# Final stage of an attention and adapter kernel: fp32 products replaced by fp32r products of split operands

## The chip, the cores and the metric

The kernel runs on one core of a Trainium2 chip. The metric is the device time of one execution in microseconds (us), from three runs. Engines: PE is TensorE's matmul, PEld its weight load, DVE is VectorE, ACT is ScalarE, POOL is GpSimd, SP is SyncE.

## The reference, cut to what matters

The input x has 64 sequences of 32 tokens with 512 features. Four residual layers follow one another; the last three are what the change touches:

```python
x = x + attention(x)                       # 32 query heads, paged cache, output projection Wo
x = x + (x @ W1.T + b1 + (x @ A1[i].T) @ B1[i].T)       # i: one adapter of rank 16 per sequence
x = x + (x @ B2[j].T) @ A2[j].T                         # no base weight, scaling 1
x = x + (x @ W3.T + b3 + 2 * (x @ A3[k]) @ B3[k])       # adapter per sequence, rank 16
```

## The kernel before

Three stages run one after the other: `project` (queries, keys, values), `attend`, and `finish`, which is from about 1760 us to the end. All that changes is in `finish`.

`finish` goes over 16 tiles of 128 tokens (four sequences). For each it multiplies the attention output by Wo: 32 heads of 128 features, in eight chunks of four heads (`project_chunk`, L1275), each head as three fp32r products high x high, low x high, high x low with 512 moving columns. An operand is split by a cast to fp32r on ACT (high part) and a subtraction on DVE (low part). Weights are split once, in tiles 0 and 1; the chunks of o are split as they come (`split_high` L1153, `split_low` L1207).

In between the chunks of tile t, every engine runs the `chain` of tile t - 1, the three adapter layers, at fixed slots: `TURN_SLOT` behind chunks 0, 2, 5, `HIDDEN_SLOT` behind chunks 1, 3, 6, `END_SLOT` behind chunks 1, 4, 6. What is before:

- Turn (L1292): PE transposes the tile's x, four blocks of 128, into bank 2, in fp32. ACT copies it to `xT` in fp32 (L1167), and for layers 0 and 2, which have a base weight, casts it to `xTh` (L1169); DVE makes `xTl` (L1216).
- Hidden product (L1302): the gathered down rows (`downT`, four adapters of rank 16, 64 columns, fp32) are loaded as weights and `xT` streams with 128 columns, four products in fp32. DVE masks the result so that each token keeps its own adapter's ranks (L1224). Base products follow for layers 0 and 2: 12 fp32r products of 512 columns (L1311).
- End (L1317): one fp32 product of `hidden` with the gathered up rows, 512 columns. Row 64 of `hidden` is all ones and row 64 of `up` holds the bias. DVE adds the result to x (L1236).

An fp32 product stands as two rows in the profile, an fp32r product as one. GpSimd gathers down and up rows of the adapters per tile (L1136, L1140), for each layer after the end of the same layer of the tile before. SP issues all other loads. The order on every engine is that of the code; waits are on semaphores. `x1_ready` counts the additions of attention to x (L1256), `x_ready` those of the layers. The last tile's chain has no chunks to run beside.

Of the kernel before, what the change touches and what calls it, by code (L numbers as in the profile page):

```python
# [24 lines left out]
P = 128  # L25
# [933 lines left out]
def finish(nc, ps, a, scratch, out):  # L959


    with ExitStack() as ctx:
# [21 lines left out]
        xT = sb("xT", [P, KT, P])  # L984
        xTh = sb("xTh", [P, KT, P], F32R)
        xTl = sb("xTl", [P, KT, P], F32R)
        down = sb("down", [P, 3, BPT, KT * RANK])
        downT = sb("downT", [P, KT, G])
        up = sb("up", [P, 3, HID])
        hidden = sb("hidden", [P, P])  # L990
        own = sb("own", [G, P])
        ident = sb("ident", [P, P])
        up_adapter = sb("up_adapter", [G, 3, TILES], I32)
        rank_row = sb("rank_row", [G, 1])
        up_row = sb("up_row", [G, 3, TILES], I32)
        up_now = sb("up_now", [G, 2, 3], I32)
        down_adapter = sb("down_adapter", [P, 3, BATCH], I32)
        partition = sb("partition", [P, 1])
        down_row = sb("down_row", [P, 3, BATCH], I32)
# [6 lines left out]
        bias_loaded = sem("bias_loaded")  # L1006
        zeroed = sem("zeroed")
        pool_passed = sem("pool_passed")
        ident_ready = sem("ident_ready")
        own_ready = sem("own_ready")  # L1010
# [8 lines left out]
        x1_ready = sem("x1_ready")  # L1019
        x_turned = sem("x_turned")  # L1020
        xT_ready = sem("xT_ready")
        xTh_ready = sem("xTh_ready")
        xTl_ready = sem("xTl_ready")
        downT_ready = sem("downT_ready")
        hidden_done = sem("hidden_done")
        hidden_ready = sem("hidden_ready")
        layer_done = sem("layer_done")
# [29 lines left out]
        HAS_BASE = {0: 0, 2: 1}  # L1057
        block = ctx.enter_context(nc.Block())
# [22 lines left out]
        def _(sp):  # L1081
# [3 lines left out]
            def tile(t, par):  # L1085
                for c in range(CHUNKS):
                    for p in loads_of(t, c):
# [10 lines left out]
                if is_number(t, 0):  # L1098
                    sp.wait_ge(zeroed, 4)
                    for layer, name in ((0, "bias1"), (2, "bias3")):  # L1100
                        sp.dma_start(up[G:G + 1, layer, :], a[name]).then_inc(bias_loaded, 16)
                else:
                    put(t - 1)
# [10 lines left out]
        def _(pool):  # L1114
            pool.dma_start(up_adapter[:, :, :], a["adapter_by_tile"]).then_inc(consts_loaded, 16)
            pool.dma_start(down_adapter[:, :, :], a["adapter_all"]).then_inc(consts_loaded, 16)
# [6 lines left out]
            def gather(t, par):  # L1123
# [8 lines left out]
                for layer in range(3):  # L1132

                    wait_all(pool, pool_passed, (layer_done, 3 * (t - 1) + layer + 1))
                    for seq in range(BPT):
                        pool.indirect_dma_start(  # L1136
                            down[:, layer, seq, :], None, a[f"down{layer + 1}"],
# [3 lines left out]
                        up[0:G, layer, :], None, a[f"up{layer + 1}"],  # L1141
# [6 lines left out]
        def _(act):  # L1148
# [7 lines left out]
            def chain(t, c):  # L1156
                if c in TURN_SLOT:
                    k = 3 * t + TURN_SLOT[c]
                    turned = ps[:, 2, :].rearrange("i (k r) -> i k r", k=KT)

                    wait(act, layer_done, k)
                    act.wait_ge(adapters_loaded[TURN_SLOT[c]], 16 * GATHERS * (t + 1))
                    act.copy(downT[:, :, :].rearrange("i k (b r) -> i b k r", b=BPT),
                             down[:, TURN_SLOT[c], :, :].rearrange("i b (k r) -> i b k r", k=KT))\
                       .then_inc(downT_ready, 1)
                    act.wait_ge(x_turned, k + 1)
                    act.copy(xT[:, :, :], turned).then_inc(xT_ready, 1)  # L1167
                    if TURN_SLOT[c] in HAS_BASE:
                        act.copy(xTh[:, :, :], turned).then_inc(xTh_ready, 1)  # L1169

            def tile(t, par):
                for c in range(CHUNKS):
# [7 lines left out]
                    if not is_number(t, 0):  # L1180
                        chain(t - 1, c)

            split_high(0, 0)
            over_tiles(act, tile)
            for c in range(CHUNKS):
                chain(TILES - 1, c)

        @block.vector
        def _(dve):
            def set_up():  # L1190

                dve.memset(up[G:P, :, :], 0.0).then_inc(zeroed, 1)  # L1192
                dve.memset(hidden[G:P, :], 0.0).then_inc(zeroed, 1)
                dve.memset(hidden[0:G, :], 0.0).then_inc(zeroed, 1)
                dve.wait_ge(zeroed, 3)
                dve.memset(hidden[G:G + 1, :], 1.0).then_inc(zeroed, 1)
                dve.wait_ge(consts_loaded, 64)
                dve.tensor_scalar(up_row[:, :, :], up_adapter[:, :, :], float(RANK), rank_row[:, 0:1],
                                  ALU.mult, ALU.add).then_inc(row_ready, 1)
                dve.tensor_scalar(down_row[:, :, :], down_adapter[:, :, :], float(P), partition[:, 0:1],  # L1200
# [11 lines left out]
            def chain(t, c):  # L1212
                if c in TURN_SLOT and TURN_SLOT[c] in HAS_BASE:
                    k = 3 * t + TURN_SLOT[c]
                    dve.wait_ge(xTh_ready, 2 * t + HAS_BASE[TURN_SLOT[c]] + 1)
                    dve.tensor_tensor(xTl[:, :, :], ps[:, 2, :].rearrange("i (k r) -> i k r", k=KT),  # L1216
# [204 lines left out]
```

## Time and profile before

| | before |
|---|---|
| median of 3 runs | 2359.49 us (2359.24 to 2362.74) |
| the profiled execution | 2359.61 us |
| its span, first to last instruction | 2357.8 us |
| PE busy, share of the span | 2302.3 us, 98% |
| DVE, ACT, POOL busy | 1741.2, 1646.3, 838.8 us |
| mean granted clock | 0.992 |

A group's row gives the mean length of an instruction, a timeline's row its start and how long it (or several merged ones, "x4") took. Matmuls are pipelined: a row's length holds more than the time after which the next one can start, so costs on PE are read from starts. A bracket at a row's end is idle time before it, and what ended it.

### The profile page before, as it was taken

To read this page: it belongs to the slowest core of one execution; us is meant where nothing else is said; L and a number is where in the kernel's file an instruction comes from. 1 tells how busy PE (TensorE), PEld (TensorE's weight loads), DVE (VectorE), ACT (ScalarE), POOL (GpSimd) and SP (SyncE) were. 2 spreads that over 40 slices of the span, in tenths; PEclk is the share of its full clock that TensorE was granted. 3 is DMA by queue.
4 is the path that set the end of the run, shared out by engine and by line. 5 is a ranking of instruction groups with operands and counts; after the bars stand their busy time and mean duration, and the time that the engine had idled before them with its cause. 6 is when DMAs were issued, how large, how long until landed. Compare 5 with 4: busy or idle time off the path is not lost. (4 is left out here: it accounts for less than half of the span.)

```text
span 2357.8 us, 53963 instructions
## 1 busy us (share of the span) xinstructions
PE 2302.3 (98%) x15264; PEld 2075.9 (88%) x15264; DVE 1741.2 (74%) x3870; ACT 1646.3 (70%) x4614; POOL 838.8 (36%) x819
## 2 busy tenths in 40 slices
PE   8999999997999999999999999999988999999998
PEld 7888888887999999999999999999975777777776
DVE  5799999957998999999999999999966222222222
ACT  4888888846998999999999999999975222222222
POOL 1233333213332333333333333333314444444443
PEclk9999999998999999999999999999999999999999
DMA  5345444348998888889888888888857333333332
GB/s 201 91 136 142 117 116 134 112 141 288 351 323 292 290 296 292 298 295 294 293 288 295 294 299 297 290 293 289 298 166 238 96 98 98 98 93 102 93 94 63
DMA packets 422143, 494.26 MB, mean 210 GB/s; under 512 B 39557, under 2 KB 342709, under 8 KB 419640
## 3 DMA queue, kind: packets, MB, share of 16 engines
q1 hardware_dynamic: 376312, 346.16, 44.9%
q0 software_dynamic: 45760, 147.31, 19.3%
q8 instruction: 25, 0.41, 0.1%
q14 instruction: 46, 0.38, 0.1%
HBM read 289.90 MB, written 88.08 MB: 160 GB/s over the span
## 5 line engine op out<-in xcount | busy, mean ns | idle before, releaser
L924 PE MATMUL banks<-a_probsT,a_v 128*128 128x128 f32 x4096 | 543.3, 276 | 6.0 <-ACT a_probsT L786 4.7
L924 PEld LDWEIGHTS banks<-a_probsT,a_v 128*128 128x128 f32 x4096 | 499.6, 193 | 6.5 <-issue 4.9
L837 DVE CUSTOM_DVE_ANT_0 a_scores<-banks,a_mask 128x544 f32<-128x544 f32 x512 | 369.8, 722 | 82.7 <-PE banks L886 59.2
L733 POOL DMA_INDIRECT a_v<-in_v_rows,a_vrow_now x248 | 259.6, 1047 | 409.9 <-PE banks L924 351.7
L779 ACT ACTIVATE a_probs<-a_scores,a_nmax 128x544 f32<-128x544 f32 x512 | 387.3, 756 | 6.7 <-DVE a_nmax L837 4.6
L786 ACT COPY a_probsT<-banks 128x512 f32<-128x512 f32 x512 | 301.0, 588 | 115.1 <-PE banks L900 112.8
L884 PE MATMUL banks<-a_kqhi 128*128 128x272 f32 x1024 | 340.6, 333 | 7.2 <-DVE a_kqlo L827 7.2
L543 PE MATMUL banks<-p_wh,p_xh 128*128 128x512 f32 x768 | 300.0, 391 | 7.6 <-DVE p_wl L400 7.6
L900 PE MATMUL banks<-e_ident,a_probs 128*128 128x128 f32 x2048 | 307.2, 273 | 0.1
L1136 POOL DMA_INDIRECT f_down<-in_down,f_down_now x192 | 217.0, 1130 | 244.6 <-PE banks L1317 199.2
L543 PE MATMUL banks<-p_wh,p_xl 128*128 128x512 f32 x768 | 299.7, 390 | 0.0
L543 PE MATMUL banks<-p_wl,p_xh 128*128 128x512 f32 x768 | 299.7, 390 | 0.0
L886 PE MATMUL banks<-a_kqhi,a_kqlo 128*128 128x272 f32 x1024 | 297.9, 291 | 0.0
L885 PE MATMUL banks<-a_kqlo,a_kqhi 128*128 128x272 f32 x1024 | 296.4, 289 | 0.0
L308 POOL TENSOR_TENSOR p_rinv<-p_mean_sq,p_minus_half 128x8 f32<-128x8 f32 x80 | 134.7, 1684 | 352.3 <-DVE p_mean_sq L460 352.3
L739 POOL TENSOR_SCALAR a_mask<-e_key_pos,a_seqlen_now 128x544 f32<-128x544 f32 x62 | 134.1, 2164 | 353.4 <-DVE a_nmax L837 353.4
L1275 PE MATMUL banks<-f_woh,f_oh 128*128 128x512 f32 x512 | 227.8, 445 | 21.7 <-DVE f_wol L1243 19.2
L851 DVE TENSOR_SCALAR a_probs<-a_probs,a_rsum 128x512 f32<-128x512 f32 x512 | 247.5, 483 | 0.0
L900 PEld LDWEIGHTS banks<-e_ident,a_probs 128*128 128x128 f32 x2048 | 244.2, 140 | 0.4 <-DVE a_probs L851 0.3
L1153 ACT CAST f_oh<-f_o_raw 128x512 fp32r<-128x512 f32 x128 | 79.7, 622 | 213.3 <-PE banks L1275 206.8
L350 ACT ACTIVATE p_xstage<-banks 128x128 f32<-128x128 f32 x640 | 174.1, 320 | 77.9 <-PE banks L543 76.5
L827 DVE TENSOR_TENSOR a_kqlo<-a_kqraw,a_kqhi 128x672 fp32r<-128x672 f32 x256 | 217.8, 851 | 8.6 <-ACT a_kqhi L770 8.6
(124 smaller groups left out, 4823.1 us busy)
## 6 DMA issues: line engine op xcount, KB each, us to landing
a_kqraw<-a_kcache SPq DMA_DIRECT2D x448, 128.0 KB
e_first_keys<-a_kcache SPq DMA_DIRECT2D x432, 128.0 KB
q_scratch<-p_xstage SPq DMA_DIRECT2D x128, 256.0 KB, 2.8
o_scratch<-a_oT SPq DMA_DIRECT2D x128, 256.0 KB, 5.6
f_o_raw<-o_scratch SPq DMA_DIRECT2D x128, 256.0 KB
e_first_keys<-q_scratch SPq DMA_DIRECT2D x32, 512.0 KB
a_kqraw<-q_scratch SPq DMA_DIRECT2D x32, 512.0 KB
p_wraw<-in_w_all SPq DMA_DIRECT2D x11, 1024.0 KB, 5.6
```

The source lines that it names most:

```text
L543: last = pe.matmul(ps[:, n % BANKS, :], x_part[:, t // X_TILES, kt, cols], w_part[:, c, kt, :], start=(kt == 0 and x_part is xh and w_part ...
L733: pool.indirect_dma_start(v[:, par, j, :], None, a["v_rows"], bass.IndirectOffsetOnAxis(ap=rows[:, j:j + 1], axis=0)).then_inc(v_loaded[pa ...
L779: act.activation(probs[:, n % SLOTS, :], scores[:, par, :], ACT.Exp, bias=nmax[:, par:par + 1], scale=-1.0, accum_out=sums[:, n % 4:n % 4 ...
L786: act.copy(probsT[:, par, :, :].rearrange("k j q -> k (j q)"), ps[:, turn_bank(n), :])\
L837: dve.tensor_tensor_reduce(scores[:, par, :].rearrange("q (a k) -> q a k", a=2), ps[:, 2 * par:2 * par + 2, 0:HALF_KEYS], mask[:, (n // HK ...
L851: dve.tensor_scalar(probs[:, n % SLOTS, 0:CACHED], probs[:, n % SLOTS, 0:CACHED], rsum[:, n % 4:n % 4 + 1], None, ALU.mult).then_inc(probs ...
L884: pe.matmul(out, kqhi[:, slot, q_cols], kqhi[:, slot, keys], start=True, stop=False)
L885: pe.matmul(out, kqhi[:, slot, q_cols], kqlo[:, slot, keys], start=False, stop=False)
L886: last = pe.matmul(out, kqlo[:, slot, q_cols], kqhi[:, slot, keys], start=False, stop=True)
L900: last = pe.transpose(ps[:, turn_bank(n), P * j:P * j + P], probs[:, n % SLOTS, P * j:P * j + P], ident[:, :])
L924: last = pe.matmul(ps[:, OUT_BANK + half, P * place:P * place + P], v[:, b_par, j, D * (n % HK):D * (n % HK) + D], probsT[:, par, j, :], s ...
L1275: last = pe.matmul(ps[:, par, :], o_part[:, c % 2, h, :], w_part[:, QUARTER * c + h, :], start=(c == 0 and h == 0 and o_part is oh and w_p ...
```

## The change

Only fp32r products are left in the final stage. ACT and DVE split x before the turn, into `xh` and `xl` as rows; PE turns both by fp32r products with an fp32r identity (`identr`) as the moving operand, into banks 2 and 3; ACT and DVE copy them back into the same tiles. The gathered down rows are split into the two halves of `downT` (high and low side by side, 128 columns), the hidden product runs over both for `xh` and `xl` and gives 128 rows of `hidden`. `hidden` and up are split too, and the end is three products. `own` has its mask twice, and up is gathered for 128 rows. The bias is added by DVE to x before the end (`biased`); it is loaded into two stages that the weights no longer need. The buffers of gathered rows are now two, taken in turn, in place of one for each layer.

```diff
@@ SyncE
+                    if is_number(t, 1) and c == 1:
+                        sp.wait_ge(w_lo_ready, HQ + KT)
+                        sp.dma_start(bias(0), a["bias1"]).then_inc(bias_loaded[0], 16)
...
@@ GpSimd
-                    wait_all(pool, pool_passed, (layer_done, 3 * (t - 1) + layer + 1))
+                    wait_all(pool, pool_passed, (down_lo_ready, 3 * t + layer - 1), (up_lo_ready, 3 * t + layer - 1))
@@ ScalarE
-            def chain(t, c):
+            def chain(t, par, c):
                 if c in TURN_SLOT:
...
+                    act.copy(xh_rows, x_now[:, layer % 2, :]).then_inc(x_hi_ready, 1)
+                    act.wait_ge(adapters_loaded[layer], 16 * GATHERS * (t + 1))
+                    wait(act, hidden_done, k)
+                    act.copy(downT[:, :, 0, :].rearrange("i k (b r) -> i b k r", b=BPT),
+                             down[:, slot(par, layer), :, :].rearrange("i b (k r) -> i b k r", k=KT))\
+                       .then_inc(down_hi_ready, 1)
                     wait(act, layer_done, k)
...
+                    act.copy(uph[:, :], up[:, slot(par, layer), :]).then_inc(up_hi_ready, 1)
                     act.wait_ge(x_turned, k + 1)
-                    act.copy(xT[:, :, :], turned).then_inc(xT_ready, 1)
-                    if TURN_SLOT[c] in HAS_BASE:
-                        act.copy(xTh[:, :, :], turned).then_inc(xTh_ready, 1)
+                    act.copy(xh[:, :, :], by_kt(ps[:, HI_BANK, :])).then_inc(xT_hi_ready, 1)
+                if c in HIDDEN_SLOT:
+                    k = 3 * t + HIDDEN_SLOT[c]
+                    act.wait_ge(hidden_ready, k + 1)
+                    wait(act, layer_done, k)
+                    act.copy(hidden_h[:, :], hidden[:, :]).then_inc(hidden_hi_ready, 1)
@@ VectorE
-                dve.memset(up[G:P, :, :], 0.0).then_inc(zeroed, 1)
-                dve.memset(hidden[G:P, :], 0.0).then_inc(zeroed, 1)
-                dve.memset(hidden[0:G, :], 0.0).then_inc(zeroed, 1)
-                dve.wait_ge(zeroed, 3)
-                dve.memset(hidden[G:G + 1, :], 1.0).then_inc(zeroed, 1)
...
+                    dve.wait_ge(x_hi_ready, k + 1)
+                    dve.tensor_tensor(xl_rows, x_now[:, layer % 2, :], xh_rows.bitcast(F32), ALU.subtract)\
+                       .then_inc(x_lo_ready, 1)
...
+                    dve.wait_ge(up_hi_ready, k + 1)
+                    dve.tensor_tensor(upl[:, :], up[:, slot(par, layer), :], uph[:, :].bitcast(F32), ALU.subtract)\
+                       .then_inc(up_lo_ready, 1)
+                    dve.wait_ge(x_turned, k + 1)
+                    dve.tensor_copy(xl[:, :, :], by_kt(ps[:, LO_BANK, :])).then_inc(xT_lo_ready, 1)
...
+                    dve.tensor_tensor(hidden_l[:, :], hidden[:, :], hidden_h[:, :].bitcast(F32), ALU.subtract)\
+                       .then_inc(hidden_lo_ready, 1)
+                    if layer in HAS_BASE:
...
+                        dve.tensor_tensor(x_now[:, 1, :], x_now[:, 0, :], bias(base), ALU.add).then_inc(biased, 1)
@@ TensorE
-                        last = pe.transpose(ps[:, 2, P * kt:P * kt + P],
-                                            x_now[:, layer % 2, P * kt:P * kt + P], ident[:, :])
+                    pe.wait_ge(x_lo_ready, k + 1)
+                    wait(pe, xT_hi_ready, k)
+                    wait(pe, xT_lo_ready, k)
+                    for x_part, bank in ((xh, HI_BANK), (xl, LO_BANK)):
+                        for kt in range(KT):
+                            last = pe.matmul(ps[:, bank, P * kt:P * kt + P], x_part[:, kt, :], identr[:, :],
+                                             start=True, stop=True)
...
-                        last = pe.matmul(ps[0:G, 4, 0:P], downT[:, kt, :], xT[:, kt, :],
-                                         start=(kt == 0), stop=(kt == KT - 1))
+                        for x_part in (xh, xl):
+                            last = pe.matmul(ps[:, HIDDEN_BANK, 0:P], downT[:, kt, :, :].rearrange("i a g -> i (a g)"),
+                                             x_part[:, kt, :], start=(kt == 0 and x_part is xh),
+                                             stop=(kt == KT - 1 and x_part is xl))
...
-                    pe.matmul(ps[:, 5 + layer, :], hidden[:, :], up[:, layer, :],
-                              start=(layer not in HAS_BASE), stop=True).then_inc(layer_done, 1)
+                    for h_part, u_part in ((hidden_h, uph), (hidden_l, uph), (hidden_h, upl)):
+                        last = pe.matmul(ps[:, 5 + layer, :], h_part[:, :], u_part[:, :],
```

On PE, the hidden product of layer 0 and what follows, in tile 1 (names are moving operand, then loaded weights; f_ is the stage). Before:

```order
L1275 MATMUL banks<-f_wol,f_oh 128x512
L1302 MATMUL banks<-f_xT,f_downT 64x128 x4
L1311 MATMUL banks<-f_bwh,f_xTh 128x512
L1311 MATMUL banks<-f_bwh,f_xTl 128x512
L1311 MATMUL banks<-f_bwl,f_xTh 128x512
```

After, the same place (the pair of L1349 stands four times):

```order
L1324 MATMUL banks<-f_wol,f_oh 128x512
L1349 MATMUL banks<-f_xh,f_downT 128x128
L1349 MATMUL banks<-f_xl,f_downT 128x128
...
L1358 MATMUL banks<-f_bwh,f_xh 128x512
L1358 MATMUL banks<-f_bwh,f_xl 128x512
```

Four fp32 products became eight fp32r ones; around them nothing moved. On VectorE, tile 1 from the splits of the base weight of layer 0 to those of layer 2. Before:

```order
L1243 TENSOR_TENSOR f_bwl<-f_stage,f_bwh 128x512 x4
L1207 TENSOR_TENSOR f_ol<-f_o_raw,f_oh 128x512
L1216 TENSOR_TENSOR f_xTl<-banks,f_xTh 128x512
L1207 TENSOR_TENSOR f_ol<-f_o_raw,f_oh 128x512
L1224 SCALAR_TENSOR_TENSOR f_hidden<-banks,f_own 64x128
L1236 TENSOR_TENSOR f_x_now<-f_x_now,banks 128x512
L1243 TENSOR_TENSOR f_bwl<-f_stage,f_bwh 128x512 x4
```

After, from the first of the operations of the turn to the split of o for chunk 3 and the next turn:

```order
L1248 TENSOR_TENSOR f_xl<-f_x_now,f_xh 128x512
L1251 TENSOR_TENSOR f_downT<-f_down,f_downT 128x4x4x16
L1256 TENSOR_TENSOR f_upl<-f_up,f_uph 128x512
L1259 CAST f_xl<-banks 128x512
L1238 TENSOR_TENSOR f_ol<-f_o_raw,f_oh 128x512
L1265 SCALAR_TENSOR_TENSOR f_hidden<-banks,f_own 128x128
L1269 TENSOR_TENSOR f_hidden_l<-f_hidden,f_hidden_h 128x128
L1276 TENSOR_TENSOR f_x_now<-f_x_now,f_stage 128x512
L1285 TENSOR_TENSOR f_x_now<-f_x_now,banks 128x512
L1292 TENSOR_TENSOR f_bwl<-f_stage,f_bwh 128x512 x4
L1238 TENSOR_TENSOR f_ol<-f_o_raw,f_oh 128x512
L1248 TENSOR_TENSOR f_xl<-f_x_now,f_xh 128x512
```

The subtraction that PE's turn waits for (L1248) is new and stands behind the split of o of its slot, in tile 1 also behind the four splits of `bwl`.

## Rows read from the trace of the kernel before

**Rows 1.** Windows: stretch; busy us (count) of PE, PEld, DVE, ACT, POOL; clock, DMA, GB/s.

```profile
1978.00:2013.00 35.00, 35.00 (x163) 27.08 (x162) 9.77 (x18) 8.51 (x16) 16.59 (x18) 1.00 0.31 97
```

**Rows 2.** Groups by line and shape, 1760 to 2360 us: count, busy, mean ns, idle.

```profile
L1275 PEld LDWEIGHTS banks<-f_woh,f_ol 128*128 128x128 f32 x512 | 98.0, 191 | 27.8 <-issue 10.8
...
L1207 DVE TENSOR_TENSOR f_ol<-f_o_raw,f_oh 128x512 fp32r<-128x512 f32 x128 | 87.5, 683 | 52.8 <-ACT f_oh L1153 52.8
L1153 ACT CAST f_oh<-f_o_raw 128x512 fp32r<-128x512 f32 x128 | 79.7, 622 | 213.3 <-PE banks L1275 206.8 <-DMA f_o_raw<-o_scratch 6.5
...
L1302 PEld LDWEIGHTS banks<-f_xT,f_downT 128*64 128x64 f32 x384 | 40.6, 137 | 18.6 <-issue 15.9 <-ACT f_xT L1167 2.7
```

**Rows 3.** Timeline of PE, one tile: start, length to the last end (us), instruction.

```profile
1986.88 0.60 PE L1292 MATMUL banks<-f_ident,f_x_now 128*128 128x128 f32 x4
...
1989.86 0.39 PE L1275 MATMUL banks<-f_wol,f_oh 128*128 128x512 f32 x1
1990.18 1.09 PE L1302 MATMUL banks<-f_xT,f_downT 128*64 128x128 f32 x8
...
1991.54 0.40 PE L1311 MATMUL banks<-f_bwh,f_xTl 128*128 128x512 f32 x1
...
1994.05 1.02 PE L1317 MATMUL banks<-f_up,f_hidden 128*128 128x512 f32 x2
...
1995.14 0.40 PE L1275 MATMUL banks<-f_woh,f_ol 128*128 128x512 f32 x1
...
2016.95 0.40 PE L1275 MATMUL banks<-f_wol,f_oh 128*128 128x512 f32 x1
...
2021.74 0.39 PE L1275 MATMUL banks<-f_wol,f_oh 128*128 128x512 f32 x1
2021.97 0.60 PE L1292 MATMUL banks<-f_ident,f_x_now 128*128 128x128 f32 x4
```

**Rows 4.** Timeline of PEld behind the turn in rows 3: start, length.

```profile
1987.21 0.19 PEld L1275 LDWEIGHTS banks<-f_woh,f_oh 128*128 128x128 f32 x1
1987.32 0.19 PEld L1275 LDWEIGHTS banks<-f_woh,f_ol 128*128 128x128 f32 x1
```

**Rows 5.** Timeline of PE in the attention stage, products with 272 moving columns.

```profile
1002.68 0.29 PE L885 MATMUL banks<-a_kqlo,a_kqhi 128*128 128x272 f32 x1
...
1003.18 0.29 PE L886 MATMUL banks<-a_kqhi,a_kqlo 128*128 128x272 f32 x1
```

**Rows 6.** Chain that ended last, tiles 0 and 1: start, us, what.

```profile
1774.79 1.34 DVE f_up L1192
...
1819.56 2.40 DVE f_bwl L1243 x4
1821.96 0.61 DVE f_ol L1207
```

**Rows 7.** Timeline of PE in tile 1: two waits for VectorE.

```profile
1810.92 0.50 PE L1275 MATMUL banks<-f_woh,f_oh 128*128 128x512 f32 x1 [1.68 <-DVE f_ol L1207]
...
1822.62 0.50 PE L1275 MATMUL banks<-f_woh,f_oh 128*128 128x512 f32 x1 [0.65 <-DVE f_ol L1207]
```

**Rows 8.** Chain that ended last, the last tile's tail, with layers 0 to 2.

```profile
2335.21 0.70 DVE f_x_now L1256
...
2341.58 0.87 PE banks L1317 x2
...
2342.57 0.70 DVE f_x_now L1236
...
2343.32 0.67 PE banks L1292 x4
...
2345.77 0.29 DVE f_hidden L1224
...
2347.34 0.70 DVE f_x_now L1236
...
2354.68 0.69 DVE f_x_now L1236
```

More of the change, by code:

```diff
@@ L983, in finish @@
         x_now = sb("x_now", [P, 2, HID])
[L984 to L989, printed above, removed]
-        hidden = sb("hidden", [P, P])
[L991 to L997, printed above, removed]
+        xh = sb("xh", [P, KT, P], F32R)
+        xl = sb("xl", [P, KT, P], F32R)
+        down = sb("down", [P, 2, BPT, KT * RANK])
+        downT = sb("downT", [P, KT, 2, G], F32R)
+        up = sb("up", [P, 2, HID])
+        uph = sb("uph", [P, HID], F32R)
+        upl = sb("upl", [P, HID], F32R)
+        hidden = sb("hidden", [P, P])
+        hidden_h = sb("hidden_h", [P, P], F32R)
+        hidden_l = sb("hidden_l", [P, P], F32R)
+        own = sb("own", [P, P])
+        ident = hidden
+        identr = sb("identr", [P, P], F32R)
+        up_row = sb("up_row", [P, 3, TILES], I32)
+        rank_row = sb("rank_row", [P, 1])
+        up_now = sb("up_now", [P, 2, 3], I32)
+        down_row = sb("down_row", [P, 3, BATCH], I32)
         partition = sb("partition", [P, 1])
-        down_row = sb("down_row", [P, 3, BATCH], I32)
         down_now = sb("down_now", [P, 2, 3, BPT], I32)
@@ L1057, in finish, with by_kt, slot, bias @@
         HAS_BASE = {0: 0, 2: 1}
+        BIAS_STAGE = [(HQ + KT - 1) % STAGES, (HQ + KT) % STAGES]
+        HI_BANK, LO_BANK, HIDDEN_BANK = 2, 3, 4
+        xh_rows, xl_rows = (part[:, :, :].rearrange("q k c -> q (k c)") for part in (xh, xl))
+        def by_kt(turned):
+            return turned.rearrange("i (k q) -> i k q", k=KT)
+        def slot(par, layer):
+            return (par + layer) % 2
+        def bias(base):
+            return stage[:, BIAS_STAGE[base], :]
         block = ctx.enter_context(nc.Block())
@@ L1097, in tile @@
                         sp.dma_start(x_in[:, :], a["x"][bass.ds(P * t, P), :]).then_inc(x_loaded, 16)
[L1098 to L1102, printed above, removed]
+                if not is_number(t, 0):
                     put(t - 1)
@@ L1180, in tile @@
                     if not is_number(t, 0):
-                        chain(t - 1, c)
+                        chain(t - 1, 1 - par, c)
+            act.wait_ge(ident_ready, 2)
+            act.copy(identr[:, :], ident[:, :]).then_inc(identr_ready, 1)
             split_high(0, 0)
@@ L1185, in _ @@
             for c in range(CHUNKS):
-                chain(TILES - 1, c)
+                chain(TILES - 1, 1, c)
         @block.vector
@@ L1307, in chain @@
                         wait(pe, x_ready, k - 2)
-                        pe.wait_ge(xTl_ready, 2 * t + base + 1)
                         for kt in range(KT):
-                            for x_part, w_part in ((xTh, bwh), (xTl, bwh), (xTh, bwl)):
+                            for x_part, w_part in ((xh, bwh), (xl, bwh), (xh, bwl)):
                                 pe.matmul(ps[:, 5 + layer, :], x_part[:, kt, :], w_part[:, base, kt, :],
-                                          start=(kt == 0 and x_part is xTh and w_part is bwh), stop=False)
+                                          start=(kt == 0 and x_part is xh and w_part is bwh), stop=False)
                 if c in END_SLOT:
@@ L1315, in chain @@
                     k = 3 * t + layer
-                    pe.wait_ge(hidden_ready, k + 1)
-                    pe.matmul(ps[:, 5 + layer, :], hidden[:, :], up[:, layer, :],
-                              start=(layer not in HAS_BASE), stop=True).then_inc(layer_done, 1)
+                    pe.wait_ge(up_lo_ready, k + 1)
+                    pe.wait_ge(hidden_lo_ready, k + 1)
+                    for h_part, u_part in ((hidden_h, uph), (hidden_l, uph), (hidden_h, upl)):
+                        last = pe.matmul(ps[:, 5 + layer, :], h_part[:, :], u_part[:, :],
+                                         start=(layer not in HAS_BASE and h_part is hidden_h and u_part is uph),
+                                         stop=(u_part is upl))
+                    last.then_inc(layer_done, 1)
             def tile(t, par):
```

116 lines of the change are left out of this document (62 added, 54 removed).

## Prediction

> **What bounds the kernel now.** I read the table of windows first, then the PE timeline of one tile, then the chain that ended last, at the two ends of the final stage where PE does wait. The change touches only that stage, some 600 of the 2357.8 us. In a window of 35 us PE is busy for 35.00 us at a granted clock of 1.00 (2.4 GHz), VectorE for 9.77, ScalarE for 8.51, GpSimd for 16.59, and the DMA share is 0.31 [rows 1]. So in the middle tiles the time is a sum over PE's queue, and whatever the other engines get is free until PE has to wait for it. One tile lasts from one turn of layer 0 to the next: 1986.88 to 2021.97, 35.09 us [rows 3]. An fp32r product with 512 moving columns follows the one before after 0.228 us (21 steps from 2016.95 to 2021.74, 4.79 us) [rows 3]. A tile has 120 of them that stay, 27.4 us; the other 7.7 us are the three turns, three hidden products and three ends of layers that the change rewrites. The profiled run took 2359.61 us, the median is 2359.49: the same, so the sum is made against 2359.6.
>
> **A turn.** Today: four transposes from 1986.88; the next 512-column product has the array from 1987.32, when the load behind it starts [rows 3, 4]. That is 0.44 us, 0.11 each. After: eight fp32r products with 128 moving columns, each with a load of 128 columns. No such product is in this trace, and this is the price on which all hangs. Its load: behind the transposes a load of 128 fp32r columns starts at 1987.21, and the next starts at 1987.32, as a load starts when the product before it begins. So 0.11 us is the least time between such products if their streams are shorter. That this is the load agrees with the lengths in the groups: 191 ns for 128 columns, 137 for 64 [rows 2], 54 ns for 64 columns, 0.107 for 128. Its stream: 512 columns take 0.228 us and 272 take 0.125 (four steps from 1002.68 to 1003.18) [rows 5], 0.43 ns per column, so 0.063 for 128. The load is the longer one, and I take p = 0.11 us. Bounds: 0.107 below; above 0.125, the spacing at 272 columns, since a shorter product should not cost more unless it is made in another way (a rival). Eight of them: 0.88, a turn costs +0.44.
>
> **A hidden product.** Today from 1989.86 to 1991.54, less the two ordinary steps of 0.228: 1.22 us for eight rows of 64 loaded columns [rows 3]. There are gaps on both sides: the row starts 0.09 after the array is free, and the load of the product behind it isn't made ahead. After: eight fp32r products on the full 128 columns, like their neighbours: 0.88, that is -0.34.
>
> **The end of a layer.** Today from 1994.05 to 1995.14 less one step: 0.86 us for an fp32 product of 512 columns. After: three fp32r products, 3 x 0.228 = 0.68: -0.18.
>
> **Middle tiles.** 3 x (0.44 - 0.34 - 0.18) = -0.24 us, and a few 0.01 us more where products behind an fp32 one are now slower: -0.27. Over 15 windows: -4 us. With p = 0.107 it would be -6, with 0.125 about +7 (48 products a tile).
>
> **What is added beside PE.** Per layer ScalarE gets a cast of the rows of x, one of up and a small one of hidden, VectorE two subtractions of 512 columns, one of 256, one of hidden, a copy and for two layers the bias; ScalarE comes to some 12 us of 35 and VectorE to some 20. That is cover enough; what counts is the order. The turn used to need one VectorE addition after the end of the layer before. Now it needs addition, ScalarE cast, VectorE subtraction: 0.39 for the last product to leave (the length of any such row) + 0.12 (from 2341.58 + 0.87 to 2342.57) + 0.70 + 0.04 + 0.62 + 0.02 + 0.69 + 0.05 = 2.63 us [rows 2, 8]. VectorE's subtraction for a chunk of o, which stands between, runs while ScalarE casts. In that time PE has the twelve products of a chunk, 12 x 0.228 = 2.74 us. So the turn is just ready, with 0.1 us to spare. I count no wait, but this cover is thin, and it is a rival. The splits of down and up lie behind it and are wanted a chunk later (3.6 us). GpSimd's gathers now wait for the split of the layer two before, where they waited for the end of the layer three before; each must be there some 20 us later, and its five issues take about 6 us. The wider gather of up (128 rows for 64) lies there too.
>
> **First tiles.** VectorE's four memsets in tile 0 go; the first alone takes 1.34 on the chain that ended last [rows 6], with the rest near 2 us, but the loads of the weights behind them are near what DMA moves: between 0 and -2, I take -1. In tile 1 PE waits twice for VectorE, 1.68 and 0.65 us [rows 7]. The first turn lies today in front of the first wait; now VectorE makes the low rows of x only after the subtraction that the wait is for, so 0.6 us of subtraction and a turn of 0.99 come behind it: +1.6. At layer 1 VectorE has the four splits of bwl and one of o in its queue until 1822.57 [rows 6]; the turn must wait for these and for its own subtraction, and costs another +1.6 less the gains so far, 0.5: +1.1. The bias load that goes ahead of four weight loads on SP's queue makes those later, yet ScalarE reaches them later too. Tiles 0 and 1: +1.7.
>
> **Tail.** Behind the last chunk nothing covers the last tile's three layers. From addition to addition they take 7.36, 4.77 and 7.34 us today [rows 8]. After, counted from the start of an addition: 0.70 + 0.04 + 0.62 + 0.02 + 0.69 + 0.04 = 2.11 to the turn; its results at 3.16 (0.67 for four today [rows 8], 0.11 for each of four more, less 0.06 for the shorter last one); VectorE's copy of the low part at 3.87; hidden products, 0.04 + 0.11 + 8 x 0.11, so base products stream from 4.9; twelve of these and the three of the end, 15 x 0.228, then 0.16 and 0.12 to the next addition: 8.6. That is +1.25 for layers 0 and 2. The splitting of hidden is over by 6.0 and hides behind the base products. Layer 1 has none: hidden's results at 5.0, then mask (0.29 [rows 8]), cast and subtraction, taken as 0.28 each, with handovers to 5.96; the end 0.11 + 0.46 + 0.39, and 0.12: 7.04, +2.3. Together +4.8.
>
> Sum: -4 + 1.7 + 4.8 = +2.5 us, 2362 us.
>
> **Rivals.** (1) Four passes. The row shows one pass at 512 and 272 columns and says nothing at 128; if the array took 128 columns in four passes as it does plain fp32, each would stream like 512 columns, 0.228 us. Price: 768 products (48 x 16) x 0.118 = +90: 2452 us. It decides as soon as a product's stream takes longer than its load; over 0.113 us the kernel is slower by more than 4.7 us. For it: no fp32r product below 272 columns is in the trace. Against: each is one instruction in the program, where plain fp32 has two rows of two passes. (2) Turns that wait, or p towards 0.125: 0.1 us in each of 45 turns is 4.5 us, and 15 ns on each product is 11 us: 2366 to 2376. For it: 0.1 us to spare in a sum of eight terms; against: each term is from a row. (3) Loads that are made further ahead, so that the stream counts: 768 x (0.063 - 0.11) = -36: 2326. Against it speaks that each load in the trace starts only when the product before begins [rows 4]. The Trainium skill (TensorE: Matmul & The Clock Gate, Back-to-back issue gap) gives about 81 ns for a sustained load and product of 128 columns; by that page's figure an estimate would be 48 x 16 x 29 ns = 22 us less, 2340. The row at 1987.21 disagrees with it for this type, with 0.11 us. (4) The small gains win: p at 0.107, memsets worth 2 us, no loss in tile 1, a tail of +3.5: 2359.6 - 6 - 2 + 3.5 = 2355, and a little under that with the roundings of p. Against it: VectorE's queue in tile 1 is in the code.
>
> **How the numbers follow.** A measurement of this kernel tells about 0.2%, 4.7 us, from no change. My forecast as worked, within that: 0.46. Rival 2: 0.28. Rival 1: 0.15. Rival 3: 0.05. Rival 4: 0.06. Faster 0.11, same 0.46, slower 0.43. Rivals 1 and 3 are left out of the range: 2353 to 2377.
>
> **What would show it.** In the timeline of PE the turn as eight products from first to next in 0.88 us (1.8 if rival 1, 0.5 if rival 3); hidden products 0.88, ends 0.68, a tile 34.8 us. PE's idle time before the turn near zero, else rival 2. In tile 1 two waits, now before the turns; 24.2 us from addition to addition in the tail for 19.5. The forecast is wrong above all if p isn't 0.11.

## The result, and the profile after

| | before | after |
|---|---|---|
| median | 2359.93 us (2359.24 to 2362.74, 4 runs) | 2377.97 us (2376.32 to 2380.39, 4 runs) |
| ratio after / before | | 1.0071, 95% interval 1.0059 to 1.0083 |
| the profiled execution, its span | 2359.61, 2357.8 us | 2376.32, 2374.5 us |
| PE, DVE, ACT busy | 2302.3, 1741.2, 1646.3 us | 2310.6, 1867.2, 1692.4 us |
| mean granted clock | 0.992 | 0.986 |

The kernel is slower by 18 us, 0.7%, where +2.5 us was predicted: 2362 us, with a range of 2353 to 2377. The spans differ by 16.7 us, and these can be cut at the same events in both traces, with each layer-0 turn as a mark (a period is the time from one layer-0 turn to the next, that is one tile):

| stretch | before | after | difference | predicted |
|---|---|---|---|---|
| start to the first gather of the final stage | 1760.27 | 1762.27 | +2.0 | 0 |
| from there to the second layer-0 turn (tiles 0 and 1) | 86.29 | 88.70 | +2.4 | +1.7 |
| 13 periods of the middle | 456.05 | 454.27 | -1.8 | -3.5 |
| last period, up to the addition that opens the tail | 32.60 | 32.87 | +0.3 | -0.3 |
| tail, from that addition to the last one | 19.47 | 33.28 | +13.8 | +4.8 |
| last addition to the end | 3.12 | 3.12 | 0 | 0 |

Five sixths of the loss is the tail. I go through the stretches in the order of the prediction. First the middle: the window of one tile after, against [rows 1] (same columns: stretch; busy us and count of PE, PEld, DVE, ACT, POOL; clock, DMA share, GB/s).

```profile
1991.00:2026.00 35.00, 35.00 (x180) 29.64 (x179) 17.93 (x33) 11.37 (x23) 15.20 (x17) 1.00 0.37 109
```

PE is still busy throughout, at full clock. VectorE has gone from 9.77 to 17.93 us of work and ScalarE from 8.51 to 11.37, and neither makes PE wait. The timeline of PE of the kernel after shows a turn, a hidden product and an end, where [rows 3] showed the old ones (start, length, instruction):

```profile
2047.20 0.56 PE L1337 MATMUL banks<-f_identr,f_xh 128*128 128x128 f32 x4
2047.59 0.61 PE L1337 MATMUL banks<-f_identr,f_xl 128*128 128x128 f32 x4
2048.04 0.45 PE L1324 MATMUL banks<-f_woh,f_oh 128*128 128x512 f32 x1
2048.33 0.40 PE L1324 MATMUL banks<-f_woh,f_ol 128*128 128x512 f32 x1
...
2050.93 0.28 PE L1349 MATMUL banks<-f_xl,f_downT 128*128 128x128 f32 x1
...
2051.71 0.45 PE L1358 MATMUL banks<-f_bwh,f_xh 128*128 128x512 f32 x1
...
2054.54 0.39 PE L1366 MATMUL banks<-f_uph,f_hidden_h 128*128 128x512 f32 x1
...
2055.22 0.39 PE L1324 MATMUL banks<-f_woh,f_oh 128*128 128x512 f32 x1
```

From 2050.93 to 2051.71 are seven steps, 0.111 us each: the price p of the prediction. The turn's eight products take 0.84 us (2047.20 to 2048.04), and the product behind is followed after 0.29 us in place of 0.228, 0.90 in all. The end is 0.68 us. Periods are 34.91 to 34.99 us, 34.95 in the mean; they were 35.07 to 35.09.

In tile 1 the timeline of PE of the kernel after, against [rows 7]:

```profile
1812.41 0.88 PE L1337 MATMUL banks<-f_identr,f_xh 128*128 128x128 f32 x4 [2.79 <-DVE f_xl L1248]
...
1813.94 0.73 PE L1324 MATMUL banks<-f_woh,f_oh 128*128 128x512 f32 x1
...
1814.90 0.63 PE L1324 MATMUL banks<-f_wol,f_oh 128*128 128x512 f32 x1
1815.33 0.63 PE L1324 MATMUL banks<-f_woh,f_oh 128*128 128x512 f32 x1
...
1817.77 0.22 PE L1349 MATMUL banks<-f_xh,f_downT 128*128 128x128 f32 x1
```

The turn now stands behind VectorE's subtraction, as predicted, and PE is idle for 2.79 us in one piece. What was not predicted stands behind it: a product of 512 columns takes 0.43 us (1814.90 to 1815.33) in place of 0.228. The window of the kernel after gives the reason in its clock column:

```profile
1812.00:1816.00 4.00, 3.59 (x13) 3.20 (x14) 2.66 (x5) 1.48 (x3) 1.61 (x2) 0.59 0.94 274
```

The granted clock is 0.59 on average from 1812 to 1816 (0.50, that is 1.2 GHz, in most of it); the window of before with the same bounds has 1.00. The same thing fills the tail. The chain that ended last, kernel after, against [rows 8] (start, us, what):

```profile
2338.10 0.70 DVE f_x_now L1305
...
2339.47 0.70 DVE f_xl L1248
...
2340.22 1.12 PE banks L1337 x8
...
2342.31 1.94 PE banks L1349 x8
2344.25 4.88 PE banks L1358 x12
...
2349.86 0.70 DVE f_x_now L1285
...
2359.66 0.70 DVE f_x_now L1285
...
2371.38 0.69 DVE f_x_now L1285
```

The first steps are nearly as predicted: 2.12 us from the addition to the turn (2.11 in the prediction), and a turn of 1.12, from its start to its results (1.05). Then the eight hidden products take 1.94 us, where the same row at full clock has 1.08 (experiment 1), and twelve base products 4.88, where 2.7 was counted. From addition to addition it is 11.76, 9.80 and 11.72 us; predicted were 8.6, 7.04 and 8.6. The clock column of two windows, and PE's idle time ahead of the first turn of the tail:

```profile
2340.00:2345.00 5.00, 3.80 (x18) 3.50 (x19) 2.14 (x6) 1.15 (x3) 2.50 (x3) 0.68 0.06 16
...
2355.00:2360.00 5.00, 3.50 (x11) 2.52 (x11) 0.92 (x3) 0.30 (x1) 0.00 (x0) 0.50 0.00 0
```

```profile
2340.22 0.66 PE L1337 MATMUL banks<-f_identr,f_xh 128*128 128x128 f32 x4 [2.59 <-DVE f_xl L1248]
```

From 2340 to 2370 the clock is between 0.50 and 0.70 in every window of 5 us. The tail of before has a clock of 1.00 in every window of 5 us from 2335 to 2355. The first turn and one window of it, in the kernel before:

```profile
2335.95 0.66 PE L1292 MATMUL banks<-f_ident,f_x_now 128*128 128x128 f32 x4 [0.84 <-DVE f_x_now L1256]
```

```profile
2340.00:2345.00 5.00, 3.44 (x16) 2.10 (x16) 0.69 (x1) 0.99 (x2) 0.00 (x0) 1.00 0.04 14
```

There PE was idle for 0.84 us before the turn, 0.67 after it and 0.22 more after the hidden product; now it is 2.59 and 0.98.

### The profile page after: what moved, and what is told of

Same layout as the page of the kernel before. It is cut to its first block and busy times, and to the rows that moved or that the text cites. A ratio compares the mean times of both kernels' runs of the same rounds, so it can differ in the third digit from the quotient of the medians.

```text
span 2374.5 us, 54873 instructions
## 1 busy us (share of the span) xinstructions
PE 2310.6 (97%) x15504; PEld 2123.2 (89%) x15504; DVE 1867.2 (79%) x4106; ACT 1692.4 (71%) x4727; POOL 812.6 (34%) x819
## 5 line engine op out<-in xcount | busy, mean ns | idle before, releaser
L1160 POOL DMA_INDIRECT f_down<-in_down,f_down_now x192 | 187.3, 975 | 273.4 <-DVE f_upl L1256 227.2
L1324 PE MATMUL banks<-f_woh,f_oh 128*128 128x512 f32 x512 | 207.8, 406 | 18.7 <-DVE f_wol L1292 18.6
L827 DVE TENSOR_TENSOR a_kqlo<-e_first_keys,a_kqhi 128x672 fp32r<-128x672 f32 x256 | 218.0, 852 | 0.0
```

What stands on the lines that cost most here:

```text
L827: dve.tensor_tensor(kqlo[:, n % RING, :].rearrange("d (j s) -> d j s", s=PSIZE), kqraw[par][:, :, n % HK, :], kqhi[:, n % RING, :].bitcast ...
L1324: last = pe.matmul(ps[:, par, :], o_part[:, c % 2, h, :], w_part[:, QUARTER * c + h, :], start=(c == 0 and h == 0 and o_part is oh and w_p ...
```

## The experiments

Theory C: the tail's excess over the prediction is the clock, which falls because PE is idle for longer ahead of each turn. Its rival: the tail's new steps are long in themselves. For the middle, the question was what sets p (load, stream or passes) and how the three edits share the small gain; for tile 1, whether the order on VectorE is the loss. The medians of before in these runs were 2361.0 to 2362.2 us.

**1. Spare products in the tail.** The kernel after, with products on data that is there in PE's idle time, in the last tile alone: nine of 512 columns ahead of a turn, three ahead of a hidden product, four ahead of the end of layer 1. Nothing reads their result.

```diff
+            def fill(count):
+                for _ in range(count):
+                    pe.matmul(ps[:, 0, :], woh[:, 0, 0:P], woh[:, 0, :], start=True, stop=True)
...
+                    if tail:
+                        fill(9)
                     pe.wait_ge(x_lo_ready, k + 1)
...
+                    if tail:
+                        fill(3)
                     pe.wait_ge(down_lo_ready, k + 1)
...
+                    if tail and layer == 1:
+                        fill(4)
                     pe.wait_ge(up_lo_ready, k + 1)
```

> The changed kernel, with spare fp32r products of 512 columns on TensorE in the last tile's chain, ahead of each wait (9 before a turn, 3 before a hidden product, 4 before the end of layer 1); they write a bank that nobody reads. Theory C: the tail (first turn of the last tile to the end of the span, 34.3 us after the change, 21.9 before) holds some 8 us that are only the clock at 1.2 GHz; with TensorE kept busy its products take their full-clock times, the tail is 26 to 28 us and the time near 2371. Rival W: the tail is long by handovers and waits alone; spare products then change nothing or cost a us or two: 2378 to 2380.

Measured: 2368.97 us (7 runs), ratio to before 1.0029 (1.0017 to 1.0040), where the kernel after had 1.0071. The chain that ended last, and a window, of this kernel:

```profile
2337.25 0.70 DVE f_x_now L1305
...
2341.47 1.08 PE banks L1357 x8
2342.55 2.80 PE banks L1366 x12
...
2346.06 0.70 DVE f_x_now L1285
...
2353.46 0.70 DVE f_x_now L1285
...
2362.29 0.69 DVE f_x_now L1285
```

```profile
2345.00:2350.00 5.00, 4.88 (x25) 3.59 (x23) 2.98 (x5) 2.04 (x4) 1.89 (x2) 1.00 0.22 66
```

The same operations, with up to 16 spare products in a layer, take 25.04 us from first to last addition, in place of 33.28: 8.2 us less. It is all on PE. Summed over the rows of the two chains the turns differ by 1.75 us, the hidden products by 2.59, the base products by 3.26 and the ends by 0.70, 8.3 together; on VectorE and ScalarE nothing differs. So theory C holds for 8.2 of the tail's 13.8 us. What is left is 8.81, 7.40 and 8.83 us from addition to addition, +5.6 over before, for +4.8 predicted (8.6, 7.04 and 8.6).

**2. The same idle time in the kernel before.** Ahead of each turn of the last tile ScalarE copies x and VectorE subtracts the copy, into a buffer that nobody reads, and PE waits for it. The products are those of before.

```diff
+                    act.copy(stage[:, 0, :], x_now[:, layer % 2, :]).then_inc(gap_hi_ready, 1)
...
+                    dve.tensor_tensor(stage[:, 1, :], x_now[:, layer % 2, :], stage[:, 0, :], ALU.subtract)\
+                       .then_inc(gap_lo_ready, 1)
...
+                if c in TURN_SLOT:
+                    pe.wait_ge(gap_lo_ready, TURN_SLOT[c] + 1)
                 chain(TILES - 1, c)
```

> The kernel before, with one thing added: in the last tile's chain ahead of each turn a cast on ScalarE and a subtraction on VectorE of 512 columns, whose results nobody reads, and TensorE waits for them. Theory C: the longer idle of TensorE ahead of the first turn (about 2.6 us in place of 1.3) lets the clock fall to 1.2 GHz and the time rises by the three pairs, 3 x 1.33 = 4 us, and by another 3 to 8: 2367 to 2372. Rival W: 4 us alone, 2364, at full clock.

Measured: 2373.12 us (4 runs), ratio 1.0045 (1.0028 to 1.0062). PE is idle for 2.21 to 2.25 us ahead of each turn, where I had expected 2.6. The chain that ended last, of this kernel:

```profile
2339.85 0.70 DVE f_x_now L1266
...
2343.76 1.97 PE banks L1317 x8
2345.73 4.40 PE banks L1326 x12
...
2351.13 0.70 DVE f_x_now L1246
...
2357.27 0.70 DVE f_x_now L1246
...
2368.33 0.69 DVE f_x_now L1246
```

From first to last addition it is 28.48 us, 9.0 more than before. In layer 1 the clock is back at 1.00 (from 2350 to 2355), though PE was idle for 2.25 us ahead of that turn as well:

```profile
2353.24 0.66 PE L1307 MATMUL banks<-f_ident,f_x_now 128*128 128x128 f32 x4 [2.25 <-DVE f_stage L1274]
```

That layer grew from 4.77 to 6.14 us, by 1.37: the price of the wait alone. Layers 0 and 2 grew by 3.9 and 3.7, of which 2.5 and 2.4 are the clock (the rows of layer 0 show 1.97 for eight hidden products that took 1.10, and 4.40 for twelve base products that took 2.99). So in the old kernel too, with no fp32r turn in it, a wait that costs 4.1 us on the chain costs another 4.9 us in clock. Theory C is shown from the other side, with its cost in two layers of three. Some 4 us of this kernel's span are a late start of the final stage (1764.49), of which more below.

**3 and 4. Turn products with half of the load, or half of the stream.** In the kernel after, for all tiles. In the first the turn covers only half of the tokens, in the second only half of the features of each block; the rest is left out.

```diff
-  pe.matmul(ps[:, bank, P * kt:P * kt + P], x_part[:, kt, :], identr[:, :],
+  pe.matmul(ps[0:P // 2, bank, P * kt:P * kt + P], x_part[:, kt, 0:P // 2], identr[:, :],
```

```diff
-  pe.matmul(ps[:, bank, P * kt:P * kt + P], x_part[:, kt, :], identr[:, :],
+  pe.matmul(ps[:, bank, P * kt:P * kt + P // 2], x_part[:, kt, :], identr[:, 0:P // 2],
```

> The changed kernel, but each of the eight products of a turn loads 64 columns in place of 128 (half of the tokens are left out, the rest of the chain runs on stale rows). If the load sets the 0.11 us of such a product, it goes to about 0.065 and a tile loses 24 x 0.045 = 1.1 us (34.94 to 33.9), the kernel 16 to 17 us. If the stream sets it, a tile stays at 34.94.

> The changed kernel, but each product of a turn moves 64 columns of the identity in place of 128 (half of each block of the turned x is left out and stale). If the load sets the 0.11 us, nothing changes: a tile of 34.94. If the stream sets it, a tile loses 1.1 us.

Measured, one run each: 2357.25 and 2372.82 us. In the traces a period of the middle is 33.81 us with half of the load (-1.14 against 34.95) and 34.86 to 34.89 with half of the stream (-0.07). I go by the periods, as the times of single runs also hold the scatter in the start of the stage (see below). The turn in the timelines of PE, first with half of the load, then with half of the stream:

```profile
1929.29 0.40 PE L1337 MATMUL banks<-f_identr,f_xh 128*64 128x128 f32 x4
...
1929.77 0.45 PE L1324 MATMUL banks<-f_woh,f_oh 128*128 128x512 f32 x1
```

```profile
1927.84 0.53 PE L1337 MATMUL banks<-f_identr,f_xh 128*128 128x64 f32 x4
...
1928.65 0.48 PE L1324 MATMUL banks<-f_woh,f_oh 128*128 128x512 f32 x1
```

Eight products with 64 loaded columns take 0.48 us, 0.06 each; with 64 moving columns they take 0.81 and not 0.84. So the weight load sets the pace of a product of 128 by 128. Four passes (rival 1) would have halved with the stream, and did not.

**5. The turn undone.** The kernel after, with the turn as before: four fp32 transposes of x into one bank, ScalarE casts them to the high part and VectorE subtracts it from the bank.

```diff
-                    pe.wait_ge(x_lo_ready, k + 1)
...
-                            last = pe.matmul(ps[:, bank, P * kt:P * kt + P], x_part[:, kt, :], identr[:, :],
-                                             start=True, stop=True)
+                    for kt in range(KT):
+                        last = pe.transpose(ps[:, HI_BANK, P * kt:P * kt + P],
+                                            x_now[:, layer % 2, P * kt:P * kt + P], ident[:, :])
...
-                    dve.tensor_copy(xl[:, :, :], by_kt(ps[:, LO_BANK, :])).then_inc(xT_lo_ready, 1)
+                    dve.tensor_tensor(xl[:, :, :], by_kt(ps[:, HI_BANK, :]), xh[:, :, :].bitcast(F32), ALU.subtract)\
+                       .then_inc(xT_lo_ready, 1)
```

> The changed kernel with the turn alone undone: TensorE turns the unsplit x with four fp32 transposes (0.44 us), ScalarE casts the turned x to its high part and VectorE subtracts; hidden products and ends stay in single passes. Theory by the terms: a tile of 34.95 - 3 x 0.44 = 33.6 us, against 35.08 before; the tail loses the cast and subtraction ahead of each turn, so TensorE's first idle is 1.3 us again, the clock holds, and it is near 22 to 24 us: about 2348 us, faster than before by 0.5%. Rival: the loss lies in the split of down, up and hidden and in the gathers, and the turn gives back little: 2365 or more.

Measured: 2346.91 us (5 runs), ratio 0.9938 (0.9924 to 0.9951): faster than both kernels. Its turn in the timeline of PE:

```profile
1935.96 0.60 PE L1329 MATMUL banks<-f_ident,f_x_now 128*128 128x128 f32 x4
1936.32 0.48 PE L1313 MATMUL banks<-f_woh,f_oh 128*128 128x512 f32 x1
```

A period is 33.54 to 33.56 us. So the split turn costs (34.95 - 33.55) / 3 = 0.47 us, and the other two edits save (35.08 - 33.55) / 3 = 0.51 us a layer; predicted were 0.44 and 0.52. The change as made gave nearly all of that back in the turn. My expectation that the clock would hold in this tail was wrong: it is 28.6 us from its first turn to the end, where I had expected 22 to 24, so that the time came near the 2348 expected is in part luck. PE is idle for 0.84 us, has the four transposes, and is idle for 1.64 us:

```profile
2318.59 0.30 PE L1341 MATMUL banks<-f_xh,f_downT 128*128 128x128 f32 x1 [1.64 <-DVE f_xl L1247]
```

```profile
2320.00:2322.00 2.00, 2.00 (x6) 1.61 (x6) 1.19 (x3) 0.60 (x2) 1.39 (x3) 0.50 0.06 16
```

**6. Rows of x first in tile 1.** The kernel after, with the cast and the subtraction of the rows of x ahead of the splits of the weights for the first two turns of tile 1.

```diff
                 for c in range(CHUNKS):
+                    if is_number(t, 1) and c == 0:
+                        high_rows(0, 0)
                     for p in pieces_of(t, c):
...
                 for c in range(CHUNKS):
+                    if is_number(t, 1) and c in (0, 2):
+                        low_rows(0, c)
                     for p in pieces_of(t, c):
```

> The changed kernel; in tile 1 alone the cast and subtraction of the rows of x stand ahead of the splits of the base weights (layer 0), and the subtraction ahead of those of layer 1. Theory: the first turn then runs behind chunk 0 with no 2.8 us of idle, the clock holds there, and tiles 0 and 1 lose 2 to 4 us (from the first instruction of the stage to the second turn of layer 0: 88.7 us after the change, 86.3 before). Rival: the splits put off make the next chunk wait by as much, nothing gained.

Measured: 2376.21 us (4 runs), ratio 1.0052 (1.0037 to 1.0068), against 1.0071 (1.0059 to 1.0083) without it; the intervals overlap. From the first gather of the stage to the second layer-0 turn its trace has 89.8 us, against 88.7. PE's timeline in this kernel:

```profile
1813.98 0.50 PE L1339 MATMUL banks<-f_woh,f_oh 128*128 128x512 f32 x1 [1.68 <-DVE f_ol L1246]
...
1828.09 0.50 PE L1339 MATMUL banks<-f_woh,f_oh 128*128 128x512 f32 x1 [1.61 <-DVE f_ol L1246]
```

The turns wait no more, but the chunks behind them do, for the split of o that now comes later. VectorE has the same work in both orders, and the wait moves from the turn to the chunk behind it. The clock did not hold there, as I had expected it to: behind each of the two waits nine products of 512 columns follow one another after up to 0.43 us (the granted clock is 0.57 from 1828 to 1832), 3.3 us in all, where the kernel after lost 1.7 in this tile. So this run does not show what the order alone is worth. Its four executions are 2369.85 to 2378.40 us; the fastest has a mean granted clock of 0.990, the others 0.985 to 0.986.

**7. The best of it.** Experiment 5 with spare products in the tail (3 ahead of a turn, 5 ahead of a hidden product, 4 ahead of the end of layer 1).

```diff
+                    if tail:
+                        fill(3)
...
+                    if tail:
+                        fill(5)
...
+                    if tail and layer == 1:
+                        fill(4)
```

> The kernel with fp32 transposes and single passes elsewhere (2346.9 us), with spare fp32r products in the last tile's chain (3 ahead of a turn, 5 ahead of a hidden product, 4 ahead of the end of layer 1). Its tail was 28.6 us from the first turn and had the clock at 1.2 GHz in part of it. Theory C: with TensorE busy the clock holds, tail near 24 us, 2342. Rival W: no change or a us more.

Measured: 2341.34 us (5 runs), ratio 0.9913 (0.9900 to 0.9927), 20 us less than before and some 37 less than the change as made. From the first turn of the tail to the end it takes 23.8 us, for 28.6 in experiment 5. Its chain and one of its windows:

```profile
2314.42 0.70 DVE f_x_now L1294
...
2335.86 0.69 DVE f_x_now L1274
```

```profile
2325.00:2330.00 5.00, 4.71 (x25) 3.56 (x26) 2.21 (x5) 1.55 (x4) 0.00 (x0) 1.00 0.02 5
```

The tail is 21.44 us between first and last addition, 2.0 more than before, whose chain has fewer hand-overs.

**8. The end undone as well.** Experiment 5 with one fp32 product at the end of a layer, and no split of hidden and up. GpSimd's gathers then wait for the end of the layer two before, where they waited for the split of its up rows.

```diff
-                    for h_part, u_part in ((hidden_h, uph), (hidden_l, uph), (hidden_h, upl)):
-                        last = pe.matmul(ps[:, 5 + layer, :], h_part[:, :], u_part[:, :],
...
+                    pe.matmul(ps[:, 5 + layer, :], hidden[:, :], up[:, slot(par, layer), :],
+                              start=(layer not in HAS_BASE), stop=True).then_inc(layer_done, 1)
```

> The kernel with fp32 transposes and single passes elsewhere (a tile of 33.55 us), but the end of a layer is one fp32 product of hidden and up again, and their splits are gone. By my terms an end costs 0.86 for 0.68 us: a tile of 33.55 + 3 x 0.18 = 34.1 us, so the hidden products alone give the other 0.33 us each against 35.08; in the tail layer 1 loses the cast and subtraction of hidden, 0.6 us or more. About 2354 us. Rival: the gain of the hidden products comes only with fp32 gone around them, then a tile is nearer 35.

Measured: 2356.91 us (10 runs), ratio 0.9978 (0.9968 to 0.9988). PE's timeline of this kernel:

```profile
1932.90 1.02 PE L1344 MATMUL banks<-f_up,f_hidden 128*128 128x512 f32 x2
...
1934.00 0.40 PE L1301 MATMUL banks<-f_woh,f_ol 128*128 128x512 f32 x1
```

A period is 34.23 us. The end in three passes saves (34.23 - 33.55) / 3 = 0.23 us and the hidden product in fp32r (35.08 - 34.23) / 3 = 0.28 us. The fp32 product costs 0.87 us, as before (1932.90 to 1934.00 less one step), and a little more in the steps behind it. From 1900 to 2180 us PE is busy throughout in both kernels, so the difference of periods is PE's work alone. The time is 3 us above the 2354 expected, and the tail is longer, not shorter: from its first turn to the end it is 30.8 us, for 28.6 in experiment 5. Layer 1 gave back 0.2 us and not 0.6, and in layer 2 the gather, which now starts only behind the end of layer 0, lands late and holds up the hidden product:

```profile
2344.27 0.44 PE L1329 MATMUL banks<-f_xh,f_downT 128*128 128x128 f32 x1 [2.51 <-DVE f_xl L1238]
```

So the periods of this kernel can be compared with the others, and its total can't.

## Why the prediction missed, step by step

The prediction called the change lost in the noise (within 4.7 us), and the kernel is slower by 17 to 18 us, clear of it. That this still lies at the upper edge of the range is luck: the edge came from rival 2, turns that wait or a higher p, and neither happened. The step that failed is the tail.

**What bounds the kernel**: right. The middle is a sum over PE's queue, at full clock, and no other engine reaches it.

**The price p**: right. 0.111 us for 0.11, and experiments 3 and 4 show its cause as the prediction had it, the load and not the stream. But the sentence that the forecast is wrong above all if p isn't 0.11 did not hold: p was right, and the forecast failed elsewhere. The Trainium skill (TensorE: Matmul & The Clock Gate, LDWEIGHTS) has the load go with the number of columns over 1.2, by which 128 columns would take an estimated 107 ns and 64 columns 53 ns; the trace agrees, with 0.111 us for 128 and 0.06 for 64 (where the stream of 128 columns, 0.063 by the prediction's rows, may be what counts). The same page's 81 ns for a sustained load and product (Back-to-back issue gap) was rival 3's companion; for fp32r the row with 0.111 us disagrees with it.

**Turn, hidden product, end**: the kinds of product were right, with errors of size. The turn cost 0.47 for 0.44: 0.84 us for the eight products, and 0.06 because the product behind them is followed late. The hidden product saved 0.28 for 0.34, partly for the same reason; the end saved 0.23 for 0.18. The sum of three layers is -0.13 us a tile (35.08 - 34.95) for the -0.24 to -0.27 worked out, so -1.8 us over 13 periods for -3.5. A difference of three terms of 0.2 to 0.5 us is halved by errors of 0.03 to 0.06 in each.

**No wait at the turn**: right. In the middle the addition starts at 1999.08, VectorE's subtraction of the rows at 2000.46:

```profile
1999.08 0.69 DVE L1285 TENSOR_TENSOR f_x_now<-f_x_now,banks 128x512 f32<-128x512 f32 x1 [2.07 <-PE banks L1366]
...
2000.46 0.69 DVE L1248 TENSOR_TENSOR f_xl<-f_x_now,f_xh 128x512 fp32r<-128x512 f32 x1
```

It ends at 2001.15, and the array is free for the turn at 2001.50: 0.3 us to spare, where the prediction had 0.1. Its 2.63 us were good (2.60 by these rows), but they count from the start of the last product of the end (1998.55), and from there PE has that product's own step and the chunk's twelve ahead of the turn, 2.95 us and not 2.74. All five waits for that subtraction (11.4 us) lie in the first tiles and the tail. So rival 2, whose range of 2366 to 2376 came near the result, is refuted in its mechanism: neither a wait nor p made the time.

**First tiles**: +2.4 us for +1.7. The waits are where they were foreseen. But by the rows of tile 1 the turn and the chunk take 1.53 and 3.83 us (1812.41, 1813.94, 1817.77), and 0.84 and 2.83 in the middle: 1.7 us there are the clock, which the prediction did not have. This split is read from the rows and no run shows it. Nor is the +2.4 itself well above the scatter. A second trace of each code agrees with it (86.7 us in experiment 2 for 86.3, 88.5 in experiment 1 for 88.7), but experiments 5 and 7, with the same code up to there, have 85.65 and 83.67. In tile 0 PE waits for the splits of Wo, and the granted clock is below 1.00 in parts of it, in the kernel before too (0.74 from 1768 to 1778).

**Tail**: the step that failed. It counted 15 products at 0.228 us, eight at 0.11 and so on for each layer, every one at full clock, because the tail of before has full clock. But it had also worked out, in the same place, that the turn would come 2.11 us behind the start of the addition, where it came after 0.74 in the kernel before. It priced the wait and not what the wait does to the work behind. Measured at full clock (experiment 1) the step would have been +5.6 for +4.8: the first hidden product stands 4.22 us behind the addition, and 4.02 was counted, so 0.2 us is missing in layers 0 and 2, and 0.36 in layer 1. The remaining 8.2 us is the clock, shown by adding work (experiment 1) and by adding idle time to the old kernel (experiment 2).

**The start of the stage**: +2.0 us in the profiled execution comes before any changed instruction. The first gather of the final stage was at 1760.27 us before and 1762.27 after, and in the traces of the experiments, with the same code up to there, it was at 1761.32, 1761.42, 1762.66, 1763.19, 1763.38, 1763.52, 1763.64 and 1764.49. It is scatter of the attention stage from one execution to another, and no effect of the change. It also says that of two single traces a difference under some 4 us means little unless it is counted from within the stage, and in tiles 0 and 1 one under 2 us even then.

With the clock in tile 1 and the tail taken out, 9.9 us, and the 2.0 of the start, 4.8 us of the 16.7 are left, for the 2.5 predicted. Of what was laid down as a test, the period (34.8 us foreseen, 34.95 found) and the two waits in tile 1 came as told; the 24.2 us of the tail came as 33.3. What stays open is when the clock falls. It comes back in experiment 2 in layer 1 and not in the kernel after. It fell in experiment 5 after idle stretches of 0.84 and 1.64 us with a short turn between them, while before it held with 0.84, 0.67 and 0.22. And in tile 1 an idle stretch of 1.68 us was followed by products at full pace in the kernel before (1810.92) and at the second turn of the kernel after (1826.68), but at half pace in experiment 6 (1813.98). So the length of one idle stretch does not decide it, and no run took these apart.

## What to carry to other kernels

With 128 loaded columns and 128 moving ones the load sets the pace, 0.11 us a product, so a transpose in two split parts costs twice the four fp32 transposes that it replaces. Here single-pass products paid at the end (an fp32 product of 512 columns) and at the hidden product (64 loaded columns). Cost every edit apart before taking them together: the hidden product and the end alone made the kernel 14 us faster than before (experiment 5), and the turn, with the idle time that it brings to the tail, took that and 18 us more.
Where a chain has no cover, write down PE's idle stretches before and after a change, and price the work behind a longer one at 1.2 GHz as well as at 2.4; products on spare data in the gap took 8.2 us back here and 4.8 us in experiment 7.

## What the runs showed of the hardware

- Behind idle stretches of 2.59 us (tail) and 2.79 us (tile 1) PE's products came to run at a granted clock of 0.50: 512 columns in 0.43 us for 0.228, eight products of 128 in 1.94 to 1.98 for 1.08 to 1.12, results included. In the tail the clock stayed at 0.50 to 0.70 in windows of 5 us for 30 us; in tile 1, where PE had no wait behind the turn, products were at full pace again from 1816.16, 3.8 us behind the turn's start. In experiment 2 it was so behind 2.21 and 2.23 us (layers 0 and 2), and not behind 2.25 us (layer 1); behind 1.68 us the clock fell in one case of three.
- Spare products that cut the first gap to 0.56 us kept the clock at 1.00 in all windows of the tail from 2335 to 2360.
- An fp32r product with 64 loaded and 128 moving columns follows its neighbour after 0.06 us, with 128 and 64 after 0.10, with 128 and 128 after 0.11.
- The first product of 512 columns behind a row of eight fp32r products with 128 columns is followed after 0.29 us in place of 0.228.
